# Five products of 512 and 256 columns in place of six of 384 in a float32 graph network's last three layers

### What is the reference?

```python
def gcn_conv(x, W, b, src, dst, n_nodes):
    h = x @ W                                   # (10000, 768) @ (768, 768)
    deg = segment_sum(ones_like(dst), dst, num_segments=n_nodes)
    dinv = where(deg > 0, rsqrt(deg), 0.0)
    norm = dinv[src] * dinv[dst]
    out = segment_sum(h[src] * norm[:, None], dst, num_segments=n_nodes)
    return out + b
...
x = layernorm(x + L2(x))                        # one gcn_conv            -> "cv"
h = relu(gcn_conv(x, W1, b1, ...))              # first half of L3        -> "c3a"
x = layernorm(x + gcn_conv(h, W2, b2, ...))     # second half, the output -> "c3b"
```

### Which lines change?

The two weight parts lie in one tensor `w_both` of 1,536 columns for each K slice: 768 columns of the rounded part, then the last 256 of the remainder, then its first 512. For a K slice there are five products: hi x columns 0:512 of the rounded part; hi x the 512 columns that hold the last 256 of the rounded part and the last 256 of the remainder; hi x the first 512 of the remainder; and lo x the rounded part in 512 and 256 columns. The second one leaves two partial sums for the last 256 output columns side by side in a bank. VectorE adds them: three instructions read the product in place of one, and the splitting of the weights has two instructions for each slice in place of one.

```diff
--- before.py
+++ after.py
@@ -28,6 +28,7 @@
 SLOPE = 0.2
 KC = D // P
 HALF = D // 2
+CUT, TAIL = 512, D - 512
 H_MAX = 12
 AGG_W = D + H_MAX
 UNROLL = 4
@@ -181,8 +182,7 @@
             third_layer(nc, g, x1, sc3, agg)
         g["rows"] = sb("rows", [P, S2, D])
         heads_pass(nc, g, a, x1, agg, x2[0:N, :])
-        for k, dt in (("w_hi", F32R), ("w_lo", F32R)):
-            g[k] = sb("next_" + k, [P, KC, D], dt)
+        g["w_both"] = sb("next_both", [P, KC, 2 * D], F32R)
         g["w_const"] = sb("next_const", [P, D])
         conv_layer(nc, g, "cv", x2, x3[0:N, :], a["L2_gnn_W"], a["L2_gnn_b"], res=x2)
         conv_layer(nc, g, "c3a", x3, x2[0:N, :], a["L3_gnn_W1"], a["L3_gnn_b1"])
@@ -2282,7 +2282,7 @@
         scrap, scrap_p = sb("scrap", [P, 1]), sb("scrap_p", [P, 1])
         stats, mv = sb("stats", [P, 2, 2, 6]), sb("mv", [P, 2, 2])
         root, rstd, shift = sb("root", [P, 2, 1]), sb("rstd", [P, 2, 1]), sb("shift", [P, 2, 1])
-        w_hi, w_lo, const = g["w_hi"], g["w_lo"], g["w_const"]
+        w_both, const = g["w_both"], g["w_const"]
         turned_ps = ctx.enter_context(nc.psum_tensor(f"{tag}_turned_ps", [P, 8, P], F32))
         prods = [ctx.enter_context(nc.psum_tensor(f"{tag}_prod{i}", [P, 2, 512], F32)) for i in range(2)]
 
@@ -2291,7 +2291,7 @@
         stored = [sem(f"stored{j}") for j in range(UNROLL)]
         indexed, scaled, built = sem("indexed"), sem("scaled"), sem("built")
         turned, hi_done, split_done = sem("turned"), sem("hi_done"), sem("split_done")
-        multiplied, prod_read, summed = sem("multiplied"), sem("prod_read"), sem("summed")
+        multiplied, prod_read, summed, tail_read = sem("multiplied"), sem("prod_read"), sem("summed"), sem("tail_read")
         halved, spread, rooted, shifted, polished = sem("halved"), sem("spread"), sem("rooted"), sem("shifted"), sem("polished")
         ready, added, kept, put = sem("ready"), sem("added"), sem("kept"), sem("put")
         arrived = [sem(f"arrived{j}") for j in range(S2)]
@@ -2381,7 +2381,10 @@
                 pick(slice(c, c + 1), c, ready)
             for s in range(KC):
                 dve.wait_ge(w_rounded, s + 1)
-                v.tensor_tensor(g["w_lo"][:, s, :], w_st[:, s, :], g["w_hi"][:, s, :].bitcast(F32), ALU.subtract).then_inc(w_split, 1)
+                v.tensor_tensor(w_both[:, s, D:D + TAIL], w_st[:, s, CUT:D], w_both[:, s, CUT:D].bitcast(F32),
+                                ALU.subtract).then_inc(w_split, 1)
+                v.tensor_tensor(w_both[:, s, D + TAIL:2 * D], w_st[:, s, 0:CUT], w_both[:, s, 0:CUT].bitcast(F32),
+                                ALU.subtract).then_inc(w_split, 1)
 
             def rest(r):
                 dve.wait_ge(r_in, r * 32 + 32)
@@ -2407,15 +2410,18 @@
             def end(t, slot, turn):
                 s2 = slot % 2
                 ys = y[:, s2, :]
-                y3, p3 = ys.rearrange("p (a f) -> p a f", a=2), prods[s2][:, :, 0:HALF]
-                c3 = const[:, :].rearrange("p (a f) -> p a f", a=2)
+                dinv = g["dinv"][:, bass.ds(t, 1)]
                 dve.wait_ge(multiplied, t + 1)
                 if at_least(t, 2):
                     dve.wait_ge(polished, t - 1)
-                v.scalar_tensor_tensor(y3, p3, g["dinv"][:, bass.ds(t, 1)], c3, ALU.mult, ALU.add).then_inc(prod_read, 1)
+                v.scalar_tensor_tensor(ys[:, CUT:D], prods[s2][:, 1, 0:TAIL], dinv, const[:, CUT:D], ALU.mult, ALU.add).then_inc(tail_read, 1)
+                v.scalar_tensor_tensor(ys[:, 0:CUT], prods[s2][:, 0, :], dinv, const[:, 0:CUT], ALU.mult, ALU.add).then_inc(prod_read, 1)
+                dve.wait_ge(tail_read, t + 1)
+                v.scalar_tensor_tensor(ys[:, CUT:D], prods[s2][:, 1, TAIL:2 * TAIL], dinv, ys[:, CUT:D],
+                                       ALU.mult, ALU.add).then_inc(prod_read, 1)
                 if not norm:
                     return
-                dve.wait_ge(prod_read, t + 1)
+                dve.wait_ge(prod_read, t * 2 + 2)
                 v.scalar_tensor_tensor(ys, res_in[:, slot, :], g["sq"][:, bass.ds(t, 1)], ys, ALU.mult, ALU.add).then_inc(summed, 1)
                 dve.wait_ge(summed, t + 1)
                 v.bn_stats(stats[:, s2, 0, :], ys[:, 0:HALF]).then_inc(halved, 1)
@@ -2451,7 +2457,7 @@
 
             def round_(s):
                 act.wait_ge(w_in[s], 16)
-                nc.scalar.activation(g["w_hi"][:, s, :], w_st[:, s, :], ACT.Copy).then_inc(w_rounded, 1)
+                nc.scalar.activation(w_both[:, s, 0:D], w_st[:, s, :], ACT.Copy).then_inc(w_rounded, 1)
             for c in range(S2):
                 act.wait_ge(added, c + 1)
                 keep(c, c % 2, kept)
@@ -2492,7 +2498,7 @@
                 if norm:
                     act.wait_ge(shifted, t * 2 + 2)
                 else:
-                    act.wait_ge(prod_read, t + 1)
+                    act.wait_ge(prod_read, t * 2 + 2)
                 if at_least(t, UNROLL):
                     act.wait_ge(stored[slot], turn * 16)
                 if norm:
@@ -2552,7 +2558,7 @@
                     pe.wait_ge(r_ready, r * 4 + (2 * j + 2))
                     add_up(j, j, j, (S2 - 1) if j == 0 else S2 - 2, (r_kept, r * 2 + 1) if j else None, r_added)
             rest_pairs(pe, rest)
-            pe.wait_ge(w_split, KC)
+            pe.wait_ge(w_split, 2 * KC)
 
             def turn_over(t, slot, turn):
                 pe.wait_ge(built, t + 1)
@@ -2566,12 +2572,15 @@
                 s2 = slot % 2
                 pe.wait_ge(split_done, t + 1)
                 if at_least(t, 2):
-                    pe.wait_ge(prod_read, t - 1)
+                    pe.wait_ge(prod_read, t * 2 - 2)
+                body, tail = prods[s2][:, 0, :], prods[s2][:, 1, :]
                 for s in range(KC):
-                    for i, (l, w) in enumerate(((hi, w_hi), (hi, w_lo), (lo, w_hi))):
-                        for a in range(2):
-                            made = nc.tensor.matmul(prods[s2][:, a, 0:HALF], l[:, s2, s, :], w[:, s, a * HALF:(a + 1) * HALF],
-                                                    start=(s == 0 and i == 0), stop=(s == KC - 1 and i == 2))
+                    h, l, w = hi[:, s2, s, :], lo[:, s2, s, :], w_both[:, s, :]
+                    nc.tensor.matmul(body, h, w[:, 0:CUT], start=s == 0, stop=False)
+                    nc.tensor.matmul(tail, h, w[:, CUT:D + TAIL], start=s == 0, stop=False)
+                    nc.tensor.matmul(body, h, w[:, D + TAIL:2 * D], start=False, stop=False)
+                    nc.tensor.matmul(body, l, w[:, 0:CUT], start=False, stop=s == KC - 1)
+                    made = nc.tensor.matmul(tail[:, 0:TAIL], l, w[:, CUT:D], start=False, stop=s == KC - 1)
                 made.then_inc(multiplied, 1)
 
             def step(t, slot, turn):
```

### What did one profiled run look like?

One profiled execution on the slowest core, in us unless ns is written; L12 is line 12 of the kernel. 1 busy time (PEld: TensorE's weight loads), 2 busy tenths in 40 slices (PEclk: granted clock), 3 DMA queues, 4 the chain that ended last, 5 costly groups with the idle time before them and its releaser, 6 DMA issues. The chain is left out here.

```text
span 3804.8 us, 64404 instructions
## 1 busy us (share of the span) xinstructions
PE 3546.8 (93%) x21127; PEld 3357.4 (88%) x21127; DVE 2426.3 (64%) x4798; ACT 1379.8 (36%) x1889; POOL 1110.1 (29%) x1537
## 2 busy tenths in 40 slices
PE   7999999999999899079996999996999998899999
PEld 6999999999999655049996999995999997899999
DVE  4877886147524599348885777774444443677777
ACT  2222232222222355026663444443333333344443
POOL 5540210314531200438883212222221121221221
PEclk9999999999999999589998999998999999999999
DMA  4777987657764599326663333333333333355554
GB/s 111 238 228 221 237 253 243 198 181 250 234 196 152 183 306 297 104 101 217 220 221 132 128 126 124 128 129 132 116 128 125 128 125 149 132 186 181 181 186 144
DMA packets 347056, 672.37 MB, mean 177 GB/s; under 512 B 83797, under 2 KB 176690, under 8 KB 346922
## 3 DMA queue, kind: packets, MB, share of 16 engines
q1 hardware_dynamic: 231706, 440.94, 37.2%
q10 hardware_dynamic: 70160, 155.79, 10.6%
q0 software_dynamic: 45056, 73.90, 6.8%
HBM read 429.79 MB, written 346.94 MB: 204 GB/s over the span
## 5 line engine op out<-in xcount | busy, mean ns | idle before, releaser
L717 DVE TENSOR_TENSOR fr_lo<-fr_turned_ps,fr_hi 128x768 fp32r<-128x768 f32 x158 | 150.5, 952 | 240.4 <-ACT fr_hi L1143 240.4
L2415 DVE SCALAR_TENSOR_TENSOR c3a_y<-c3a_prod,dinv,next_const 128x768 f32<-128x768 f32 x79 | 80.4, 1018 | 289.4 <-PE c3a_prod L2573 289.4
L1287 PE MATMUL fr_prod<-fr_w_hi,fr_hi 128*128 128x396 f32 x948 | 256.1, 351 | 0.0
L1287 PE MATMUL fr_prod<-fr_wu_hi,fr_hi 128*128 128x396 f32 x948 | 255.3, 350 | 0.0
L2573 PE MATMUL c3a_prod<-next_w_hi,c3a_hi 128*128 128x384 f32 x948 | 249.1, 344 | 0.0
L2573 PE MATMUL c3b_prod<-next_w_hi,c3b_hi 128*128 128x384 f32 x948 | 249.1, 344 | 0.0
L2573 PE MATMUL cv_prod<-next_w_hi,cv_hi 128*128 128x384 f32 x948 | 249.0, 344 | 0.0
L1287 PE MATMUL fr_prod<-fr_wu_lo,fr_hi 128*128 128x396 f32 x948 | 248.9, 344 | 0.0
L1287 PE MATMUL fr_prod<-fr_w_lo,fr_hi 128*128 128x396 f32 x948 | 248.5, 343 | 0.0
L1287 PE MATMUL fr_prod<-fr_w_hi,fr_lo 128*128 128x396 f32 x948 | 248.5, 343 | 0.0
L1287 PE MATMUL fr_prod<-fr_wu_hi,fr_lo 128*128 128x396 f32 x948 | 248.2, 343 | 0.0
(11 more groups left out here) (592 smaller groups left out, 9029.9 us busy)
## 6 DMA issues: line engine op xcount, KB each, us to landing
fr_ins<-in_x_dram SPq DMA_DIRECT2D x156, 384.0 KB
x<-fr_zrow SPq DMA_DIRECT2D x156, 384.0 KB, 4.9
x<-up_x_o ACTq DMA_DIRECT2D x78, 396.5 KB, 3.9
h<-fr_outs SPq DMA_DIRECT2D x78, 396.0 KB, 2.6
u<-fr_outs SPq DMA_DIRECT2D x78, 396.0 KB, 2.7
up_ut<-u SPq DMA_DIRECT2D x78, 396.0 KB, 4.8
agg<-fr_zrow SPq DMA_DIRECT2D x78, 390.0 KB, 5.8
hds_row<-x SPq DMA_DIRECT2D x78, 384.0 KB
```

Of the source, the lines that this page charges most:

```text
L717: v.tensor_tensor(lo[:, s2, :, :], turned_ps[:, 0:KC, :], hi[:, s2, :, :].bitcast(F32), ALU.subtract).then_inc(split_done, 1)
L1287: made = nc.tensor.matmul(prods[s2][:, bank, 0:c1 - c0], l[:, s2, s, :], w[:, s, c0:c1], start=(s == 0 and i == 0), stop=(s == KC - 1 and ...
L2415: v.scalar_tensor_tensor(y3, p3, g["dinv"][:, bass.ds(t, 1)], c3, ALU.mult, ALU.add).then_inc(prod_read, 1)
```

### How long did it take before?

| | |
|---|---|
| measured time, median of three | 3808.07 us |
| span of the profiled execution | 3804.8 us |
| PE / PEld busy | 3546.8 us (93%) / 3357.4 us (88%) |
| DVE / ACT / POOL busy | 2426.3 (64%) / 1379.8 (36%) / 1110.1 us (29%) |
| products at L2573, in each of the three layers | 3 operand pairs x948, 128x384, mean 336 to 344 ns |
| 3400 to 3700 us (in c3b) | PE 300.00 us busy, DVE 227.38, ACT 124.86, granted clock 1.00, DMA share 0.54 |
| DVE reading the product, L2415 in c3a | x79, mean 1018 ns, 289.4 us idle before it, all for PE |

### What did the forecast say?

The prediction took TensorE's gapless product stream to bound the last three layers: 3,808 - 19 (one product fewer a K slice) + 2 (VectorE behind each layer's last tile, weight splitting) = 3,791 us, between 3,776 and 3,812.

### Faster or slower?

The kernel needs nearly the same time, 0.21% more.

The changed kernel took 3816.59 us, the median of 20 runs (3812.54 to 3824.23), against 3808.18 us before (20 runs, 3801.8 to 3819.2). The ratio is 1.0021, with a 95% interval of 1.0014 to 1.0027: slower by some 8 us. The forecast was 19 us less and 2 us given back, 3,791 us.

The account below looks back on a forecast made before the run.

Parts of the forecast that it names:

- 19 us less: TensorE, last three layers: one product of six dropped saves 13.3 ns x 6 slices x 79 tiles x 3 layers.
- 2 us given back: Cost of VectorE's longer reading, showing once behind each layer's last tile, plus the finer splitting of the weights: about 2 us.
- TensorE's stream sets the time of the three layers: In the last three layers, 79 tiles each, TensorE's products run without a gap while VectorE and ScalarE wait.
- VectorE's extra work: Reading the product in three instructions instead of one 768-column reading of 1,018 ns adds about 0.7 us a tile.
- the slack before the transposes: Last layer: VectorE finishes the next x 1.4 us before the transposes needing it start, so its extra work stays hidden.
- 32 fixed: Each TensorE product costs one cycle a column plus 32 cycles, 13.3 ns, read from 416 cycles for 384 columns.
- The forecast's own doubt: Products of 396 columns took 181.8 ns, so most excess may go with columns; nothing gained, about 3,810 us.
- The forecast's way to slower: Dependent VectorE readings exceed the slack by 0.2 us in each of 158 normalizing-layer tiles: 3,823 us; chance of slower 0.09.
- the weight load's floor: 128-column TensorE products follow one another at 111.5 ns, taken as the weight load's limit; 256-column ones, at 120 ns, stay above.

### Why was the prediction wrong?

**What held.** TensorE's stream sets the time of the three layers, and the column count stays. With VectorE's three readings put back to one (the second partial sum then left out), the kernel with five products still took 3814.39 us, 1.0027 (1.0017 to 1.0037) of the one with six, and its tile period stayed at 6.932 us. VectorE's extra work is about 0.5 us a tile (from the first reading of the product to the next step 1.66 us, 1.14 before) where 0.7 was estimated, and the slack before the transposes shrank from 1.40 to 0.91 us without being used up. The 2 us that the forecast gave back outside the tile periods can't be read off: in the two profiled executions all that lies outside them grew by 0.8 us, of 8.7 in the span, and the single stretches before, between and behind the layers moved by 2.2 us down to 1.7 us up.

**The step that failed.** The forecast read the 416 cycles of a 384-column fp32r product as 384 for its columns and 32 fixed, and so took one product fewer for 32 cycles saved. The split was only arithmetic on a single size. Nine products of 256 columns in place of six of 384 gave 117.4 to 118.6 ns each, 26 to 28.6 cycles over the columns; products of 384 have 32; products of 512, one after another, take 232.5 ns on average, 46 cycles over, where the forecast's reading gives 226.7. So five products cost 4 x 232.5 + 118.5 = 1,049 ns a K slice where six cost 1,040, and where a fixed 32 cycles promised 1,027. Two things are in that miss. The fixed part is nearer 5 to 9 ns than 13.3 (an estimate, by a line through 256 and 384 columns); with it alone, at 228 to 229 ns for 512 columns, five products would still have been 5 to 9 ns a slice cheaper than six. What turned the gain into a loss is that 512 columns in a row take 3 to 4 ns more than that line.

**The main cause.** Four fp32r products of 512 columns follow one another with only a 256 behind each four, and in that order a product of 512 takes 232.5 ns on average, where alternating with one of 256 it takes about 229. Splitting just one of the four into two of 256, with all else left as in the five-product kernel with one reading, gave a slice of 1,040 ns and a period of 6.897 us again, as before the change (3810.99 us, 1.0007 (0.9998 to 1.0016) of it). A tile took 6.932 us in place of 6.899, and over 78 periods in each of three layers that is 7.9 us, of the 8.4 by which the medians differ. The product that was saved does not make up for it. The 232.5 ns are a mean: in the later slices of a tile the products of 512 lie 228 to 238 ns apart, and a slice lasts 1,042 or about 1,052 ns.

**The forecast's own doubt** was that most of the excess goes with the columns, nothing is gained and the time is about 3,810 us. It pointed the right way, and it too was short of the result: the excess grows faster than the columns between 384 and 512 in a row, and from 256 to 384 it grows more slowly than they do. The row on which the doubt rested, products of 396 columns in an earlier stage at 181.8 ns, is 40.4 cycles over its columns, 8.4 more than the 32 at 384; between 384 and 512 in a row the excess grows by only 14 cycles for 128 columns. That earlier stream was not looked into. The range up to 3,812 us ended below the 3816.59 measured. The forecast's way to slower, VectorE past its slack, did not happen.

**What it is not.** Six products of 384 columns ordered so that most follow one into the same PSUM bank took 3805.41 us, 1.0 (0.9991 to 1.0009) of the original order; five products with one sent to a third bank, so that none follows one into its own bank, took 3815.91 us and kept the longer period of 6.932 us. Six products of 512 and 256 with the weights in two tensors, and six with the weights in the joint tensor, both had a period of 6.897 us, so the place of the weights does not matter.

**What it belongs to.** With both parts of the weights and of x in bf16 a product of 384 follows the last after 162.2 to 162.5 ns instead of 173.4, the whole kernel takes 0.9758 (0.9741 to 0.9775) of the time, and with five products 0.9749 (0.9733 to 0.9765). There a slice of five takes 972.5 ns and one of six 975: one product fewer saves its 2.5 ns, as the forecast's kind of sum would have it, only that the fixed part is that small. Nearly all of the excess, and the extra 10 ns of the five, go with the four-byte operands. The Trainium skill, on the page "TensorE: Matmul & The Clock Gate", section "Wait — 56ns, not 53.3ns?", puts the distance of products at the upper clock at N / 2.4 GHz + about 2.5 ns; by it 384 columns would take an estimated 162.5 ns. The bf16 trace agrees, with 162.2 to 162.5, and the fp32r traces do not follow it, with 173.4.

**What stays open.** Changing the type changed the columns read and the weight loads at once: a load's record is 98 ns in bf16 and 188 ns in fp32r, which the profile lists as f32. The Trainium skill says on the same page, under "Weight-path perf modes — Fast Weight Load (FWL) and DoubleRow", that the fast load is on for 128 weights of a type other than FP32, and the two durations are in line with it. Whether the load or the stream of four-byte columns takes the extra cycles was not tried apart, so that the 111.5 ns between products of 128 columns are the weight load's floor, as the forecast took it, is not shown either. Nor is it shown why 512 columns are cheaper alternating with 256, or why some slices of the five last 1,042 and others 1,052 ns; no other order with two or three products of 512 in a row was run.

### What carries over to other kernels?

Before a number of products is traded for fewer and wider ones, measure the new width, of the same type and in the order in which it will run. One size can't tell a fixed cost from one that grows with the columns. Here even two sizes would have misled: a line through 256 and 384 columns gives 228 to 229 ns for 512 and still a gain, where four of 512 in a row took 232.5 and made a loss.

Where an engine is the bottleneck, fewer instructions help only if it spends time on each instruction. In this stream the columns, 2,304 a slice either way, and their type were what counted: halving the bytes of the operands, at the price of digits, was worth 2.4% of the kernel, and cutting a sixth of the instructions lost 0.2%.

Look at all stages of one kind. That c3a, with VectorE half idle, grew as much as c3b was a sign, before any further run, that VectorE was not the cause.

### What did the runs show of the hardware that was not expected?

- The excess of an fp32r product over one cycle a column at 2.4 GHz depends on its size and on its neighbours: 26 to 28.6 cycles at 256 columns, 32 at 384, 46 on average at 512 in a row, about 38 at 512 with a 256 between (229 ns).
- The average at 512 in a row hides a pattern: the later K slices of a tile with four products of 512 and one of 256 last 1,053, 1,042, 1,052, 1,052 and 1,042 ns (medians over the tiles of c3b, and within 1 ns of it in cv). No cause was found.
- In bf16 the excess is 2.2 to 2.5 ns at 384 columns (162.2 to 162.5 ns) and about the same at 512: the four of a slice take 0.86 to 0.87 us, some 215.6 ns each, against 213.3 for the columns.
- The nine products of 256 took 351 to 352 ns a triple in cv and 356 ns in c3a and c3b, with the same tensors, sizes and granted clock (1.00): periods of 6.985 us (544.8 us over 78 tiles) and 7.058 us. No cause was found for that 1%.
- A run of products of 384 columns in which four of six follow one into the same PSUM bank is as fast as one in which none does (period 6.897 us). With full banks the one such pair among five products costs nothing either: sent to a third bank, it left the period at 6.932 us.
